# A language-model block on eight cores: the end stage rebuilt, the first tile's receptance mixing moved to GpSimd

## The chip, the cores and the metric

The kernel runs on all eight cores of one Trainium2 chip. Each core has five engines with queues of their own: TensorE (PE; its weight loads are listed apart as PEld), VectorE (DVE), ScalarE (ACT), GpSimd (POOL) and SyncE (SP, which here only issues DMAs). The metric is the device time in microseconds of the slowest core. The program is the same on every core; there is no communication between cores.

## The reference

```python
h = one_hot(x) @ e                                # x: 4 x 512 token ids, e: 8000 x 256
n = layernorm(h)
q, k, v = n @ Wq.T, n @ Wk.T, n @ Wv.T            # 16 heads of 16 channels
h = h + softmax(q k.T / 16) v
n = layernorm(h)
prev = n shifted by one token (zeros ahead of the first)
xr = mu_r * n + (1 - mu_r) * prev;  xk = mu_k * n + (1 - mu_k) * prev
h = h + sigmoid(xr @ W_r.T) * (square(relu(xk @ W_k.T)) @ W_v.T)
```

## The kernel before

A core takes half a sequence: 256 query tokens in two tiles (t = 0, 1) of 128, and the keys of all 512 tokens. The rows of the table are gathered, normalised, transposed and projected. For the softmax, heads go in groups of four: `GROUP` lists eight groups (tile, quarter of the heads) in the order 0 0 1 0 0 1 1 1 by tile, so group 4 is the last of tile 0, and groups 2, 5, 6 and 7 belong to tile 1. A group takes two steps of two heads; there are 16 steps.

In each step TensorE makes scores (`scores_transposed`), ScalarE exponentiates them (L560), and TensorE sums the weighted values of the group before (`weighted_sums`, L940), which also makes the softmax denominators. The sums of a group are copied out of PSUM into `pvT` (`sums_out`: ScalarE L478, or VectorE L710 for groups 4 to 6), transposed back by TensorE (the "oT" task, L962) into the bank `ps_bg`, and divided and added to the residual `h2`. For groups 0, 1, 2 and 5 (`POOLED`) that last part lies on POOL (`normalise`: rden L410, attn L412, h2 L417); for the others on VectorE (`denominators` L648, `weigh` L654, `residual` L663).

The tasks that share `ps_bg` are written out by hand: `SHARED_AT` says after which step each is issued, and every one waits until the one before it has been read. Each engine has its own fixed order of instructions, and engines are tied by semaphores only.

When a tile has all its groups, its second layernorm follows: statistics in two pieces (`statistics`, L639), `norm2_centre` (L719 to L723, which makes `yc`), the power that gives 1/sqrt on POOL (`rstd2_of`, L422), `norm2_scale` (L729, which makes `yn`), two transpositions on TensorE (`transpose_norm2`, L1000), and copies to `ynT` by ScalarE (L506) and VectorE (L714).

Then comes the channel mix, for each tile and in two halves c of the channels. VectorE makes `dT` = previous minus own token (L739), then `xkT` and `xrT` (both by `mixed`, L746). TensorE makes the k products (`key_mixing`, L1007), the receptance products (`receptance`, L1015) and the value products (`value_mixing`, L1023: one piece for tile 0, two for tile 1), with small fillers between them (`keep_warm`, L831). ScalarE does relu (L512) and tanh (L516), VectorE the squares (L755), the gate `(tanh + 1) * values` (L763) and the finish `0.5 * gated + h2` (L769); SP sends three outputs (L317).

The end of VectorE's queue reads, in the before:

```python
denominators(6); weigh(6); residual(6); mix_k(0); denominators(7); statistics(1, 0)
weigh(7); mix_r(0, 0); residual(7); mix_r(0, 1); statistics(1, 1); norm2_centre(1)
square(0); norm2_scale(1); yT_out(1, 1); mix_k(1); mix_r(1, 0); mix_r(1, 1)
gate(0); square(1); finish(0); gate(1); finish(1); gate(2); finish(2)
```

## Time and profile before

| | |
|---|---|
| three runs | 69.78, 69.80, 69.89 us; median 69.80 |
| the profiled execution | 69.28 us |
| its span, slowest core (core 5) | 67.3 us |
| spans of the eight cores | 66.8 to 67.3 us |
| PE busy | 59.9 us (89%), 710 matmul records |
| DVE busy | 46.5 us (69%), 118 instructions |
| ACT busy | 34.3 us (51%), 73 instructions |
| POOL busy | 30.5 us (45%), 63 instructions |
| DMA | 4.96 MB, 74 GB/s in the mean |
| granted TensorE clock | 9 tenths or more in all 40 slices |

All profile lines are of the slowest core. Times are microseconds from the start of the span. A line of the timeline gives start, duration, engine, source line, operation, out<-in, and how many instructions were merged into it (x2); in brackets the idle time before it and who ended that. A merged line's duration is the time in which its instructions ran, and a next line may begin before it ends, since an engine's instructions overlap a little.

### The profile page before, as it was taken

The page shows a single profiled execution, that of the slowest core. Times are in us where ns is not written, and L with a number is a line of the kernel's source. Part 1 is how long each engine was busy: PE and PEld are TensorE (multiplying, and loading weights), DVE is VectorE, ACT ScalarE, POOL GpSimd, SP SyncE. Part 2 cuts the span into 40 slices and gives each one's busy share as a digit, 9 for nine tenths or more (in the row PEclk, how much of TensorE's full clock was granted, in tenths as well). Part 3 has the DMA queues.
Part 4 walks back from the last instruction along what each step waited for, and adds up shares of the span by engine and source line. Part 5 has one row for each costly group of instructions (what it writes and reads, how often), then busy time and mean ns, then how long its engine had stood idle before and what let it go on. Part 6 is the DMA issues. An engine that isn't in the chain of part 4 may idle for free.

```text
span 67.2 us, 1854 instructions; the slowest of 8 cores (66.8 to 67.3 us)
## 1 busy us (share of the span) xinstructions
PE 59.9 (89%) x710; PEld 44.1 (66%) x710; DVE 46.5 (69%) x118; ACT 34.3 (51%) x73; POOL 30.5 (45%) x63
## 2 busy tenths in 40 slices
PE   0899978999999999979999999999999997979930
PEld 0899956989963236555566666666678865858920
DVE  2290199439997696397785787877955858969760
ACT  0160146696364030696586897958778952330400
POOL 5388636428979960202020283838685364030000
PEclk9999999999999999999999999999999999999999
DMA  0688623204899995610441332200000000000022
GB/s 0 95 143 228 148 80 93 74 0 117 190 141 248 179 130 64 181 49 16 107 88 70 46 118 61 104 6 0 11 0 11 0 0 0 0 0 0 0 78 78
DMA packets 5194, 4.96 MB, mean 74 GB/s; under 512 B 978, under 2 KB 4210, under 8 KB 5186
## 3 DMA queue, kind: packets, MB, share of 16 engines
q1 hardware_dynamic: 4578, 3.81, 27.1%
q0 software_dynamic: 320, 0.85, 5.3%
q10 hardware_dynamic: 288, 0.20, 2.3%
q8 instruction: 5, 0.08, 0.5%
q14 instruction: 3, 0.02, 0.1%
HBM read 2.18 MB, written 0.26 MB: 36 GB/s over the span
## 4 chain that ended last, share of the span: by engine, by line
PE 61%; DVE 12%; issue 11%; POOL 4%; ACT 4%; DMA 2%; POOLq 1%; DVEq 0%; ACTq 0%
PE ps_st L920 11%; PE ps_mx L899 10%; PE ps_pv L940 7%; PE ps_st L860 5%; DVE neg_max L630 4%; ACT probs L560 3%; PE ps_st L851 3%; PE ps_mx L851 3%; DVE v_aug L595 3%; DMA id_i<-ids 2%; PE ps_st L841 2%; PE ps_mx L887 2%; PE ps_bg L962 2%; PE ps_bg L851 2%; POOL rden L410 2%
## 5 line engine op out<-in xcount | busy, mean ns | idle before, releaser
L630 DVE TENSOR_REDUCE neg_max<-ps_mx 128x1 f32<-128x512 f32 x32 | 20.8, 684 | 6.5 <-PE ps_mx L899 6.5
L560 ACT ACTIVATE probs<-ps_st 128x1024 f32<-128x1024 f32 x16 | 16.1, 1020 | 2.6 <-PE ps_st L920 2.1
L831 PE MATMUL ps_mx<-ident_b 128*128 128x128 bf16 x110 | 8.6, 253 | 2.4 <-POOL ident_b L327 1.9
L899 PE MATMUL ps_mx<-k_stack,q_stack 96*128 96x512 bf16 (+1 forms) x30 | 9.8, 382 | 0.6 <-DVE neg_max L630 0.4
L831 PEld LDWEIGHTS ps_mx<-ident_b 128*128 128x128 bf16 x110 | 8.2, 117 | 2.6 <-POOL ident_b L327 1.9
L920 PE MATMUL ps_st<-q_stack,k_stack 98*128 98x128 bf16 x128 | 9.6, 220 | 0.0
L920 PEld LDWEIGHTS ps_st<-q_stack,k_stack 98*128 98x128 bf16 x128 | 7.8, 99 | 1.8 <-issue 1.6
L365 POOL CAST m_part<-neg_max 128x4 bf16<-128x4 f32 x8 | 1.5, 186 | 14.6 <-DVE neg_max L630 14.6
L940 PE MATMUL ps_pv<-probs,v_aug 128*32 128x128 f32 x192 | 7.5, 278 | 0.1
L940 PEld LDWEIGHTS ps_pv<-probs,v_aug 128*32 128x32 f32 x192 | 4.6, 109 | 2.6 <-issue 2.0
L899 PEld LDWEIGHTS ps_mx<-k_stack,q_stack 96*128 96x128 bf16 (+1 forms) x30 | 2.8, 96 | 4.2 <-DVE neg_max L630 2.2
L333 POOL DMA_INDIRECT h_all<-e,id_c x4 | 4.1, 1023 | 2.1 <-DVE id_c L592 1.2
L860 PE MATMUL ps_st<-wT,xnT 128*128 128x256 f32 x16 | 4.7, 405 | 0.0
L484 ACT COPY mT<-ps_bg 8x128 bf16<-8x128 bf16 x7 | 1.7, 250 | 5.3 <-PE ps_bg L958 5.3
L410 POOL TENSOR_TENSOR rden<-sums,minus_one 128x4 f32<-128x4 f32 x4 | 4.1, 1021 | 0.6 <-ACT sums L487 0.6
L600 DVE BATCH_NORM_STATS2 stats<-h_all 128x6 f32<-128x256 f32 x4 | 1.7, 423 | 3.1 <-DMA h_all<-e,id_c 3.1
L340 POOL TENSOR_TENSOR rstd<-veps,half 128x1 f32<-128x1 f32 x4 | 2.5, 638 | 2.3 <-DVE veps L604 2.3
L860 PEld LDWEIGHTS ps_st<-wT,xnT 128*128 128x128 f32 x16 | 2.7, 189 | 1.2 <-issue 0.9
L422 POOL TENSOR_TENSOR rstd<-veps,half 128x1 f32<-128x1 f32 x2 | 1.2, 603 | 4.2 <-DVE veps L721 4.2
L616 DVE TENSOR_SCALAR q_masked<-q_part,consts 128x256 bf16<-128x256 bf16 x2 | 3.0, 1523 | 0.0
L962 PE MATMUL ps_bg<-ident,pvT 128*128 128x128 f32 x8 | 2.5, 316 | 0.5 <-ACT pvT L478 0.5
L452 ACT ACTIVATE xn<-xc,rstd 128x256 f32<-128x256 f32 x4 | 2.0, 509 | 1.7 <-POOL rstd L340 1.7
(147 smaller groups left out, 106.3 us busy)
## 6 DMA issues: line engine op xcount, KB each, us to landing
wT<-w SPq DMA_DIRECT2D x6, 256.0 KB, 2.7
k_stack<-k_part SPq DMA_DIRECT2D x9, 128.0 KB, 3.1
q_stack<-q_part SPq DMA_DIRECT2D x10, 64.0 KB, 3.0
k_stack<-k_part POOLq DMA_DIRECT2D x2, 128.0 KB, 3.4
k_stack<-k_part ACTq DMA_DIRECT2D x1, 128.0 KB, 5.6
q_stack<-mT SPq DMA_DIRECT2D x8, 2.0 KB
out<-y SPq DMA_DIRECT2D x1, 128.0 KB, 1.7
out<-y SPq DMA_DIRECT2D x2, 64.0 KB, 1.5
```

The lines of the kernel that those rows point to most:

```text
L333: nc.gpsimd.indirect_dma_start(h_all[:, t, :], None, e, bass.IndirectOffsetOnAxis(ap=id_c[:, t:t + 1], axis=0)).then_inc(gathered[t], 16)
L410: nc.gpsimd.tensor_tensor(rden[:, G, :], heads[:, :, D], minus_one[:], ALU.pow).then_inc(rden_pool, 1)
L560: nc.scalar.activation(probs[:, first:first + PAIR].rearrange("p h t q -> p (h t q)"), ps_st[s % 2][:].rearrange("p h t q -> p (h t q)"), ...
L616: nc.vector.tensor_scalar(q_masked[:, h], q_part[:, 0, 0:2, 0:P], consts[:, MASK0 + h:MASK0 + h + 1], None, ALU.mult).then_inc(masked_read ...
L630: nc.vector.tensor_reduce(neg_max[:, n:n + 1], ps_mx[n % 2][:], AX.X, ALU.max, negate=True).then_inc(mx_reduced, 1)
L831: mm(bank[:, 0:P], ident_b[:], ident_b[:], start=True, stop=True)
L851: last = mm(unit_bank[u][:, tile * P - t0:(tile + 1) * P - t0 + extra], wT[:, m, k, c * P:(c + 1) * P], xnT[:, k, tile * P:(tile + 1) * P ...
L860: last = mm(v_bank[t // 2][:, (t % 2) * C:(t % 2 + 1) * C], xnT[:, c, own(t)], wT[:, WV, c, :], start=(c == 0), stop=(c == NC - 1))
L899: mm(ps_mx[n % 2][:], q_stack[0:rows, head, own(t)], k_stack[0:rows, head, :], start=True, stop=True).then_inc(mx_ready, 1)
L920: last = mm(ps_st[s % 2][:, i, kt, :], k_stack[0:KS + NM, g * GH + h, own(kt)], q_stack[0:KS + NM, g * GH + h, own(t)], start=True, stop=True)
L940: last = mm(pv_bank[G][h * VW:(h + 1) * VW, :], v_aug[:, kt, g * GH + h, :], probs[:, (G % 2) * GH + h, kt, :], start=(kt == 0), stop=(kt ...
L962: last = nc.tensor.transpose(ps_bg[:, 0:P], pvT[:, i % 2, :], ident[:])
```

## The change

- *Four heads at once.* The sums of the last group (7) no longer run as two halves of two heads, each behind its own exponential, but as four parts (one for each quarter of the keys) of all four heads, behind the last exponential. The transposition of the first tile's `yn` stands behind the first of the four parts; the transpositions of groups 6 and 7 stand behind all of them. That of group 7 has columns of its own in the bank and no longer waits for group 6 to be read.
- *One chain.* Groups 6 and 7 (neighbouring heads of tile 1) are divided, added and counted together on VectorE over 128 columns (`last_two_groups`). The two pieces of the statistics of tile 1 are now halves, not three quarters and one.
- *Group 4's transposition* (the last of tile 0) is issued between the second and third quarter of group 5's sums, not behind them.
- *Receptance mixing of tile 0* goes from VectorE's `mixed` to POOL, as a scaling and an addition for each half, ahead of the power for tile 1.
- *Mixing order.* `mix_k` does dT, xkT for one half of the channels and then for the other. `key_mixing` takes both output halves for one input half before the next.
- *Squares of tile 0* go to ScalarE, which also makes `sigmoid` = 0.5 tanh + 0.5 for tile 0. VectorE's gate of tile 0 becomes one product (`gate_whole`), placed ahead of the receptance mixing of tile 1; the addition of `h2` for tile 0 goes to POOL, behind the gate and behind all squares.
- The three outputs have a semaphore each.

```diff
+        oT_bank = (GROUPS - 1) * (ps_bg[:, 0:P],) + (ps_bg[:, P:2 * P],)
...
             for n, (t, cols, _) in enumerate(fv_pieces):
-                sp.wait_ge(y_ready, n + 1)
+                sp.wait_ge(y_ready[n], 1)
...
@@ POOL
+            pool.wait_ge(mu_loaded, 16)
+            for c in range(NC):
+                pool.wait_ge(d_ready, c + 1)
+                nc.gpsimd.tensor_scalar(weighted[:, c, :], dT[:, c, own(0)], mu_c[:, 0, c:c + 1], None, ALU.mult
+                                        ).then_inc(weighted_ready, 1)
+            for c in range(NC):
+                pool.wait_ge(weighted_ready, c + 1)
+                nc.gpsimd.tensor_tensor(xrT[:, c, own(0)], weighted[:, c, :], ynT[:, c, own(0)], ALU.add
+                                        ).then_inc(r_mixed, 1)
             rstd2_of(1)
+
+            pool.wait_ge(gated_ready, 1)
+            pool.wait_ge(squared, NC * NQ)
+            nc.gpsimd.tensor_tensor(y[:, 0, :], gated[:, 0, :], h2[:, 0, :], ALU.add).then_inc(y_ready[0], 1)
@@ ScalarE
             relu_of(0)
+            for c in range(NC):
+                act.wait_ge(relu_done, c + 1)
+                nc.scalar.activation(kaT[:, c, own(0)], relu[:, c, own(0)], ACT.Square).then_inc(squared, 1)
             tanh_of(0)
             yT_out(1, 0)
+            act.wait_ge(tanh_done, 1)
+            nc.scalar.activation(sigmoid[:], tanh[:, 0, :], ACT.Copy, bias=0.5, scale=0.5).then_inc(sigmoid_ready, 1)
             relu_of(1)
@@ VectorE
             def statistics(t, piece):
-                cols = slice(0, (NG - 1) * GH * D) if piece == 0 else slice((NG - 1) * GH * D, C)
-                dve.wait_ge(h2_ready[t], NG - 1 + piece)
+                late = NQ if t else 1
+                edge = (NG - late) * GH * D
+                cols = slice(edge, C) if piece else slice(0, edge)
+                dve.wait_ge(h2_ready[t], NG if piece else NG - late)
...
+            def last_two_groups():
+                t, cols, both = 1, slice(C // 2, C), slice(GROUPS - 2, GROUPS)
+                heads = ps_bg[:, 0:2 * P].rearrange("p (h w) -> p h w", h=2 * GH)
+                ratios = rden[:, both, :].rearrange("p g h -> p (g h)")
+                dve.wait_ge(full["oT"], GROUPS)
+                nc.vector.reciprocal(ratios, heads[:, :, D]).then_inc(rden_ready, 1)
+                dve.wait_ge(rden_ready, len(GROUPS_OF_DVE) - 1)
+                nc.vector.tensor_tensor(attn[:, t, cols].rearrange("p (h d) -> p h d", h=2 * GH), heads[:, :, 0:D],
+                                        ratios.unsqueeze(2).broadcast_to([P, 2 * GH, D]), ALU.mult
+                                        ).then_inc(taken["oT"], 2)
+                dve.wait_ge(taken["oT"], GROUPS)
+                nc.vector.tensor_tensor(h2[:, t, cols], attn[:, t, cols], h_known[:, t, cols], ALU.add
+                                        ).then_inc(h2_ready[t], 2)
...
                                             ALU.subtract).then_inc(d_ready, 1)
-                for c in range(NC):
                     dve.wait_ge(d_ready, NC * t + c + 1)
                     mixed(1, t, c, xkT, k_mixed)
...
+            def gate_whole(n):
+                t, cols, bank = fv_pieces[n]
+                dve.wait_ge(sigmoid_ready, 1)
+                dve.wait_ge(fv_full, n + 1)
+                nc.vector.tensor_tensor(gated[:, t, cols], sigmoid[:], bank, ALU.mult).then_inc(gated_ready, 1)
...
-            denominators(GROUPS - 2)
-            weigh(GROUPS - 2)
-            residual(GROUPS - 2)
             mix_k(0)
-            denominators(GROUPS - 1)
             statistics(1, 0)
-            weigh(GROUPS - 1)
-            mix_r(0, 0)
-            residual(GROUPS - 1)
-            mix_r(0, 1)
+            last_two_groups()
             statistics(1, 1)
             norm2_centre(1)
-            square(0)
             norm2_scale(1)
             yT_out(1, 1)
             mix_k(1)
+            gate_whole(0)
             for c in range(NC):
-                mix_r(1, c)
-            gate(0)
+                mixed(0, 1, c, xrT, r_mixed)
             square(1)
-            finish(0)
             gate(1)
@@ TensorE
-            def key_mixing(t, i):
+            def key_mixing(t):
                 for c in range(NC):
                     pe.wait_ge(k_mixed, NC * t + c + 1)
-                    last = mm(fk_bank[t][i], wT[:, WF, c, i * P:(i + 1) * P], xkT[:, c, own(t)],
-                              start=(c == 0), stop=(c == NC - 1))
-                last.then_inc(fk_full, 1)
+                    for i in range(NC):
+                        last = mm(fk_bank[t][i], wT[:, WF, c, i * P:(i + 1) * P], xkT[:, c, own(t)],
+                                  start=(c == 0), stop=(c == NC - 1))
+                        if c == NC - 1:
+                            last.then_inc(fk_full, 1)
...
+                at_end = SHARED_AT[s, END]
                 for kt in sums:
                     weighted_sums(G - 1, kt)
+                    if kt == 1 and s == STEPS_OF * LAST[0] + 4:
+                        for kind, i in at_end:
+                            shared(kind, i)
+                        at_end = ()
...
-            for pair in range(STEPS_OF):
-                for kt in range(NT):
-                    weighted_sums(GROUPS - 1, kt, range(pair * PAIR, (pair + 1) * PAIR))
-                    if pair == 0 and kt == 1:
-                        for kind, i in SHARED_AT[STEPS, END]:
-                            shared(kind, i)
-                        transpose_norm2(0)
-            for kind, i in SHARED_AT[STEPS + STEPS_OF, MIDDLE]:
+            for kt in range(NT):
+                weighted_sums(GROUPS - 1, kt)
+                if kt == 0:
+                    transpose_norm2(0)
+            for kind, i in SHARED_AT[STEPS, END] + SHARED_AT[STEPS + STEPS_OF, MIDDLE]:
                 shared(kind, i)
```

## Rows read from the trace of the kernel before

**Rows 1.** The chain of waits in order of time, its end: start, us, what.
```profile
61.37 0.45 PE ps_st L831 x8
...
64.19 0.30 DVE gated L763
```

**Rows 2.** The timeline of all engines, 46 to 58 us.
```profile
50.43 1.08 PE L940 MATMUL ps_mx<-probs,v_aug 128*32 128x128 f32 x32
...
53.22 1.04 ACT L560 ACTIVATE probs<-ps_st 128x1024 f32<-128x1024 f32 x1
...
54.00 0.35 DVE L729 TENSOR_SCALAR yn<-yc,rstd 128x256 f32<-128x256 f32 x1 [0.34 <-POOL rstd L422]
...
54.80 0.20 PEld L1000 LDWEIGHTS ps_mx<-ident,yn 128*128 128x128 f32 x2
...
55.17 1.09 PE L940 MATMUL ps_st<-probs,v_aug 128*32 128x128 f32 x24
...
55.27 0.44 ACT L506 COPY ynT<-ps_mx 128x128 f32<-128x128 f32 x2 [0.82 <-PE ps_mx L1000]
...
55.62 0.29 POOL L412 TENSOR_TENSOR attn<-sums,rden 128x64 f32<-128x64 f32 x1
...
56.05 0.38 POOL L417 TENSOR_TENSOR h<-attn,h_known 128x64 f32<-128x64 f32 x1
...
56.35 0.27 ACT L478 COPY pvT<-ps_st 128x128 f32<-128x128 f32 x1 [0.64 <-issue]
56.73 0.14 PEld L962 LDWEIGHTS ps_bg<-ident,pvT 128*128 128x128 f32 x1 [0.74 <-issue]
...
57.10 0.18 DVE L648 RECIPROCAL rden<-ps_bg 128x4 f32<-128x4 f32 x1 [0.25 <-PE ps_bg L962]
```

**Rows 3.** The timeline of all engines, 53 to 67.5 us.
```profile
58.23 0.22 DVE L639 BATCH_NORM_STATS2 stats<-h 128x6 f32<-128x64 f32 x1
...
58.45 1.10 PE L1015 MATMUL ps_mx<-wT,xrT 128*128 128x256 f32 x4
...
58.96 0.59 POOL L422 TENSOR_TENSOR rstd<-veps,half 128x1 f32<-128x1 f32 x1 [2.52 <-DVE veps L721]
...
60.06 0.20 PEld L1000 LDWEIGHTS ps_st<-ident,yn 128*128 128x128 f32 x2 [0.57 <-DVE yn L729]
...
60.75 0.48 DVE L739 TENSOR_TENSOR dT<-ynT 128x128 f32<-128x128 f32 x2
...
61.15 0.61 DVE L746 SCALAR_TENSOR_TENSOR xkT<-dT,mu_c,ynT 128x128 f32<-128x128 f32 x2
...
61.68 0.61 DVE L746 SCALAR_TENSOR_TENSOR xrT<-dT,mu_c,ynT 128x128 f32<-128x128 f32 x2
...
62.50 0.73 PEld L1015 LDWEIGHTS ps_st<-wT,xrT 128*128 128x128 f32 x4
```

**Rows 4.** VectorE's groups by shape, 45 to 67 us: count, busy us, mean ns.
```profile
L755 DVE TENSOR_TENSOR kaT<-relu 128x128 f32<-128x128 f32 x4 | 1.1, 288 | 0.2 <-ACT relu L512 0.2
...
L763 DVE SCALAR_TENSOR_TENSOR gated<-tanh,ps_mx 128x256 f32<-128x256 f32 x1 | 0.4, 414 | 0.0
```

**Rows 5.** POOL's groups by shape, the whole span.
```profile
L353 POOL TENSOR_TENSOR q_rest<-q_full,q_part 128x256 f32<-128x256 f32 x2 | 1.3, 674 | 0.0
...
L396 POOL TENSOR_SCALAR halo_centred<-halo_h,halo_mv,consts 1x256 f32<-1x256 f32 x1 | 1.2, 1232 | 0.0
...
L353 POOL TENSOR_TENSOR k_rest<-k_full,k_part 128x512 f32<-128x512 f32 x1 | 1.2, 1166 | 0.0
...
L327 POOL TENSOR_SCALAR_AFFINE_SELECT ident<-ident 128x128 f32<-128x128 f32 x1 | 0.3, 282 | 0.2 <-POOL ident_b L324 0.2
```

**Rows 6.** The instructions of line 739: ns least/median/most, first and last start.
```profile
L739 DVE TENSOR_TENSOR dT<-ynT x4: 280/283/385, 55.7 to 60.9; 128x128 f32<-128x128 f32 x4
```

**Rows 7.** The timelines of VectorE and of POOL from 14 and 10 us on.
```profile
16.43 2.27 DVE L616 TENSOR_SCALAR q_masked<-q_part,consts 128x256 bf16<-128x256 bf16 x1
...
17.45 1.16 POOL L345 TENSOR_TENSOR k_rest<-k_full,k_part 128x512 f32<-128x512 f32 x1
```

More of the change, by code:

```diff
@@ L157, in build @@
         relu, kaT = sb("relu", [P, NC, TQ]), sb("kaT", [P, NC, TQ])
+        sigmoid, weighted = sb("sigmoid", [P, C]), sb("weighted", [P, NC, P])
         tanh, gated, y = sb("tanh", [P, NQ, C]), sb("gated", [P, NQ, C]), sb("y", [P, NQ, C])
@@ L224, in build @@
         fr_full, tanh_done = sem("fr_full"), sem("tanh_done")
-        fv_full, gated_ready, y_ready, out_done = sem("fv_full"), sem("gated_ready"), sem("y_ready"), sem("out_done")
+        fv_full, gated_ready, y_ready, out_done = sem("fv_full"), sem("gated_ready"), sems("y_ready", 3), sem("out_done")
+        sigmoid_ready, weighted_ready = sem("sigmoid_ready"), sem("weighted_ready")
         kinds = ("mT", "oT", "halo_s", "halo_pT", "halo_sums", "halo_row", "halo_col")
@@ L240, in operands @@
             return tensors[0][:, c, t0:t0 + n], tensors[1][:, c, :, t0:t0 + n], tensors[2][:, c, t0:t0 + n]
-        PV_DONE = [NT * (G + 1) for G in range(GROUPS - 1)] + [NT * (GROUPS - 1 + STEPS_OF)]
+        PV_DONE = [NT * (G + 1) for G in range(GROUPS)]
         def own(t):
@@ L747, in mixed @@
                                                ynT[:, c, own(t)], ALU.mult, ALU.add).then_inc(done, 1)
-            def mix_r(t, c):
-                mixed(0, t, c, xrT, r_mixed)
             def square(t):
@@ L769, in finish @@
                 nc.vector.scalar_tensor_tensor(y[:, t, cols], gated[:, t, cols], 0.5, h2[:, t, cols],
-                                               ALU.mult, ALU.add).then_inc(y_ready, 1)
+                                               ALU.mult, ALU.add).then_inc(y_ready[n], 1)
             for n in range(AHEAD):
@@ L954, in shared @@
                     before, j = tasks[n - 1]
-                    pe.wait_ge(taken[before], j + 1)
+                    if (kind, i) != ("oT", GROUPS - 1):
+                        pe.wait_ge(taken[before], j + 1)
                 if kind == "mT":
@@ L961, in shared @@
                     pe.wait_ge(pvT_ready, i + 1)
-                    last = nc.tensor.transpose(ps_bg[:, 0:P], pvT[:, i % 2, :], ident[:])
+                    last = nc.tensor.transpose(oT_bank[i], pvT[:, i % 2, :], ident[:])
                 if kind == "halo_s":
@@ L1081, in _ @@
                         shared(kind, i)
+                at_end = SHARED_AT[s, END]
                 for kt in sums:
                     weighted_sums(G - 1, kt)
+                    if kt == 1 and s == STEPS_OF * LAST[0] + 4:
+                        for kind, i in at_end:
+                            shared(kind, i)
+                        at_end = ()
                 for n in maxima[2:]:
                     scores_for_max(n)
-                values_after((s, 3))
-                for kind, i in SHARED_AT[s, END]:
+                for kind, i in at_end:
                     shared(kind, i)
-            for pair in range(STEPS_OF):
-                for kt in range(NT):
-                    weighted_sums(GROUPS - 1, kt, range(pair * PAIR, (pair + 1) * PAIR))
-                    if pair == 0 and kt == 1:
-                        for kind, i in SHARED_AT[STEPS, END]:
-                            shared(kind, i)
-                        transpose_norm2(0)
-            for kind, i in SHARED_AT[STEPS + STEPS_OF, MIDDLE]:
+            for kt in range(NT):
[3 more added lines that the diff above has]
+            for kind, i in SHARED_AT[STEPS, END] + SHARED_AT[STEPS + STEPS_OF, MIDDLE]:
                 shared(kind, i)
-            for i in range(NC):
-                key_mixing(0, i)
+            key_mixing(0)
             keep_warm(8, st_bank[3])
@@ L1105, in _ @@
             keep_warm(8, st_bank[3])
-            for i in range(NC):
-                key_mixing(1, i)
+            key_mixing(1)
             receptance(1)
```

## The prediction

> **What bounds the kernel now.** I read the chain of waits first, from its end. It runs back through the products of the second token tile on TensorE [rows 1]: fillers (L831), k products, then receptance products, and after them the gating on VectorE. So TensorE's queue sets the last five microseconds, and it starts them when the second tile's normalised rows arrive. Next I read the timeline of 50 to 58 us on all engines, to see what makes those rows late. There the softmax sums of the last head group run in two halves of two heads [rows 2], ScalarE copies them out, TensorE transposes them back, and VectorE divides, adds the residual and takes statistics. The reader should see that from the reciprocal at 57.10 [rows 2] to the power on POOL at 58.96 [rows 3] everything is one line on VectorE, with foreign work inside it, and that POOL is idle before that power. Last I read the end of VectorE's queue [rows 3], then the groups by shape for prices [rows 4, 5], and the places where VectorE and POOL overlap [rows 6, 7].
>
> The sum is made against this execution: 69.28 us, a span of 67.3 on its core, so 1.98 lie around it, and I take them as unchanged. The median of the runs is 69.80, 0.52 above the profiled one; I add the difference of the sum to the median.
>
> **The change part by part.**
>
> *Transposition of group 4 amid group 5's sums.* The 32 matmul records of these sums take 1.08 us from 50.43 [rows 2]; going after half of them, the transposition comes 0.5 earlier, and the first tile's scaling (yn, 54.00 to 54.35) moves to about 53.5. That alone pays nothing at its end: the transposition of yn now stands behind a first quarter of the last group's sums, and these wait for the last exponential, which ends at 53.22 + 1.04 = 54.26 [rows 2]. That wait is what is late next.
>
> *Four heads at once.* In the before, 24 records of two heads take 1.09 us, as long as 32 records of four heads (1.08) [rows 2]. So four heads cost 0.27 a quarter instead of 0.36. Start: 54.26 plus 0.10 (a ScalarE copy that ends at 56.62 releases a weight load at 56.73 [rows 2]) = 54.36. The transposition of yn follows at 54.63 instead of 54.80. The remaining three quarters start 0.37 later as now (54.80 to 55.17), at 55.00, and end at 55.81; ScalarE's copy follows by 0.09 (56.26 to 56.35), at 55.90 instead of 56.35. That is 0.45 gained, and the last transposition's result is at VectorE 0.75 after that, at 56.65 instead of 57.10 [rows 2]. The separate column range for it takes one wait away that is never late, and costs nothing.
>
> *First tile's mixing on VectorE.* The copies of ynT move with the transposition, from 55.27 to 55.10 [rows 2], the first ends at 55.37. Now dT and xkT alternate, and each xkT waits for its own dT: dT 0.28, xkT 0.35, dT 0.28, xkT 0.35 with about 0.04 between dependent ones, and 0.2 for the two additions of POOL that they meet (below). The last xkT ends near 56.75 (now 56.85), the statistics of half a tile behind it near 56.98, so the reciprocal starts at 56.9, not at the 56.65 that TensorE would allow. Half of that gain is lost in VectorE's queue.
>
> *One chain for the last groups.* Reciprocal 0.18 + 0.04; weighting and residual over 128 columns at 0.29 each (the 128x128 product in [rows 4]) + 0.03 each; so statistics start at 57.76. I add 0.10 for POOL, which makes 57.86. From there to the power the before takes 58.96 - 58.23 = 0.73 [rows 3] with 64 columns; with 128 columns 0.79, an estimate from the same product's slope. The power starts at 58.65 instead of 58.96: **0.31 earlier.**
>
> *Receptance mixing on POOL.* Two scalings and two additions of 128x128, queued ahead of that very power. POOL is free at 56.43 [rows 2]. An addition: 0.67 for 256 columns and 1.17 for 512 [rows 5] give 0.43 for 128. No row is a one-scalar scaling. From below, a mask fill of 128x128 takes 0.28; from above, a scaling with two scalars over 256 columns takes 1.23, which with a fixed part of 0.18 makes 0.71 for 128. I take 0.55, nearer to the same opcode. Line: 56.43 + 1.10 + 0.86 + 0.1 for meetings = 58.5 (57.9 to 58.9 by the bounds). It just clears 58.65. The receptance products of the first tile then start at 58.55 instead of 58.45 and are through, 1.1 later, at 59.65, just before the transposition of the second tile needs TensorE (60.06 - 0.31 = 59.75 [rows 3]). If the line ends later, both the power and these products go with it, one for one.
>
> *The meeting of POOL and VectorE.* One dT takes 385 ns where the others take 280 to 283 [rows 6], and it is the one that starts at 55.67 while POOL weights group 5 (55.62 to 55.91 [rows 2]). Both read two tensors. That is 0.10 for a POOL operation of 64 columns. A VectorE scaling of bf16 data was worse off: it took 2.27 us from 16.43, until POOL's subtraction of 17.45 to 18.61 was done [rows 7]. The Trainium skill, "SBUF — State Buffer", section "Who interferes with whom", says that an instruction of VectorE with two SBUF inputs contends with a POOL instruction that reads SBUF, and that whoever is second is blocked altogether. The 0.10 here is less than the 0.24 that was left of POOL's operation; the 2.27 agrees. By the rule the residual would be held to the end of a POOL operation, and the sum would be some 0.3 higher. I take 0.10 and keep the rest as a rival.
>
> *ScalarE's squares and sigmoid.* Two squares at 0.27 (a 128x128 copy [rows 2]) lie between the first tile's relu and its tanh, which waits for receptance anyway; one pass over twice as many columns, under 0.54 by the same row, lies between the ynT copy and the second relu, which waits for the k products. Cover gone, each would delay the second tile's copy by its own length. They free VectorE of 0.5 us behind yc, but yn waits for the power there, so nothing is gained.
>
> *The second tile's mixing.* This is where the change costs. Now dT, dT, xkT, xkT, xrT, xrT run without a dependent neighbour: 60.75 to 62.29, start to start 0.20 (60.75 to 61.15 for two) and 0.265 (61.15 to 61.68) [rows 3]. TensorE starts receptance at 62.50, bound by its own k products. After: dT +0, xkT +0.32, dT +0.58, xkT +0.90, then the whole gate (0.41 long for 256 columns [rows 4], 0.33 until the next starts) at +1.17, xrT at +1.50 and +1.76, end +2.10: 62.86 on the old clock. Receptance starts at 62.91, **0.41 later**, and with it both value products, the tanh and the gate at 64.19. The earlier first half of the k products gains nothing, since fillers hold TensorE until 61.8 [rows 1].
>
> *The finish of the first tile on POOL.* VectorE loses an operation in a gap. POOL adds 128x256 (0.67) behind the last square, so that transfer leaves some 0.5 later, near 64.3, still a microsecond before the last one. Nothing is queued on POOL behind it; on SP the second output waits for it in order but is ready only later. The separate semaphores cost nothing there.
>
> Sum: -0.31 + 0.41 = **+0.1 us**: 69.4 for a profiled execution like this one, 69.9 for the median.
>
> **The rivals.**
> 1. *Forecast, 69.9 (69.65 to 70.15), chance 0.45.* For it: the two terms are each read off queues; they cancel nearly.
> 2. *POOL's line holds up VectorE, 70.2 to 70.8, chance 0.22.* If the residual is blocked for one POOL addition it ends 0.3 later, the power starts at 58.95, and the gain is gone: +0.4. If it is kept out until the line ends at 58.4, it ends at 58.7 and the power starts at 59.5: +1.0. A scaling of 0.71 has a like effect, 58.9. Speaks for it: the 2.27; against it: only 0.10 on the dT. By the skill's rule this would be the outcome.
> 3. *Faster: POOL short and without harm, 69.6 and below, chance 0.28.* Place: 56.4 to 58.5 on POOL. If the scalings cost 0.3 the line ends by 58.0, the first tile's mixing is 0.2 quicker and the residual 0.1; the power starts at 58.35 or before, 0.6 earlier, and +0.41 leaves -0.2. It decides from a power at 58.40 on. The closer VectorE is to TensorE's 56.65, the more there is: 69.4 at best.
> 4. *The output transfer of the first tile ends last.* It would have to leave a microsecond later still; 0.05, with all else, to the slow side.
>
> **Numbers.** Within 0.2% (0.14 us) a measurement of this kernel can't tell a change from none. Of case 1, 0.24 lies within it, 0.14 above, 0.07 below; of case 3, 0.25 below and 0.03 within; cases 2 and 4 are slower. That makes 0.32, 0.27 and 0.41. Cases of both signs hold much, so the range reaches from 69.3 to 70.6, with about 0.1 left out on each side.
>
> **What would show it.** Right: the last group's sums start 0.1 behind the last exponential and take near 1.4 with the transposition inside; the power of the second tile starts near 58.65 on this clock; POOL's four operations are back to back from 56.4 to 58.5; and receptance of the second tile starts 0.4 later after that tile's first dT than now (2.15 instead of 1.75), held by VectorE. Wrong: a power before 58.4, or after 58.9, or receptance of the second tile not held by the mixing.

## Result and profile after

The changed kernel takes **71.37 us** (median of 6 executions, 71.20 to 72.19) against 69.94 (69.78 to 71.02) of the kernel before on the same chip: ratio **1.0192, 95% interval [1.0141, 1.0242]**. The forecast was 69.9, the range 69.3 to 70.6. The ratios in this document leave out the executions that count as slow (one die over 1% longer than the other at a lower granted clock, or over 1.5% above the fastest of the same kernel), while the medians hold all.

The profiled execution took 71.42 us. The program is the same on all cores, and so are its steps: five stretches between instructions that both kernels have differ by at most 0.05 us from core to core. They are bounded by the start of group 5's sums, the last exponential, the reciprocal of the last groups, the second tile's power on POOL, VectorE's copy of that tile's transposition, the last finish, and the span's end.

| us | sums to exp. | to reciprocal | to power | to copy | to finish | together | finish to end |
|---|---|---|---|---|---|---|---|
| before | 2.79 | 3.88 | 1.86 | 1.58 | 4.49 | 14.60 | 2.27 |
| after | 3.03 | 3.72 | 1.82 | 1.60 | 4.97 | 15.14 | 2.26 (core 3: 3.75) |

The columns are distances between starts of these instructions. So the order of work accounts for +0.54 of the +1.43. The first half of it is in the timeline of the kernel after, core 3 (start, length, engine and line; its clock stands 0.04 behind that of [rows 2]):

```profile
50.47 0.65 PE L972 MATMUL ps_mx<-probs,v_aug 128*32 128x128 f32 x16
...
51.05 0.33 PE L995 MATMUL ps_bg<-ident,pvT 128*128 128x128 f32 x1
...
51.31 0.65 PE L972 MATMUL ps_mx<-probs,v_aug 128*32 128x128 f32 x16
...
51.88 1.07 PE L952 MATMUL ps_st<-q_stack,k_stack 98*128 98x128 bf16 x16
...
53.50 1.04 ACT L576 ACTIVATE probs<-ps_st 128x1024 f32<-128x1024 f32 x1
...
54.60 0.43 PE L972 MATMUL ps_st<-probs,v_aug 128*32 128x128 f32 x8 [0.16 <-ACT probs L576]
...
55.32 0.86 PE L972 MATMUL ps_st<-probs,v_aug 128*32 128x128 f32 x24
...
56.30 0.27 ACT L494 COPY pvT<-ps_st 128x128 f32<-128x128 f32 x1 [0.43 <-issue]
...
56.61 0.14 PEld L995 LDWEIGHTS ps_bg<-ident,pvT 128*128 128x128 f32 x1 [0.36 <-ACT pvT L494]
```

Group 5's sums, 1.08 us in one piece before [rows 2], now run from 50.47 to 51.96 with the transposition between. The last scores are queued behind them on TensorE, and the last exponential, on which everything after depends, starts 0.24 later. From the exponential on the new order does gain: the last transposition starts 56.61 - 53.50 = 3.11 after it, against 56.73 - 53.22 = 3.51 [rows 2].

The second half, from 56.8 on (answers to [rows 3]), same core:

```profile
56.87 1.29 POOL L443 TENSOR_SCALAR weighted<-dT,mu_c 128x128 f32<-128x128 f32 x2
...
57.22 0.19 DVE L688 RECIPROCAL rden<-ps_bg 128x8 f32<-128x8 f32 x1
...
57.51 0.29 DVE L690 TENSOR_TENSOR attn<-ps_bg,rden 128x128 f32<-128x128 f32 x1
...
57.91 0.29 DVE L694 TENSOR_TENSOR h<-attn,h_known 128x128 f32<-128x128 f32 x1
...
58.13 0.82 POOL L447 TENSOR_TENSOR xrT<-weighted,ynT 128x128 f32<-128x128 f32 x2
58.23 0.29 DVE L662 BATCH_NORM_STATS2 stats<-h 128x6 f32<-128x128 f32 x1
...
59.04 0.61 POOL L425 TENSOR_TENSOR rstd<-veps,half 128x1 f32<-128x1 f32 x1
...
59.10 1.10 PE L1050 MATMUL ps_mx<-wT,xrT 128*128 128x256 f32 x4 [0.79 <-POOL xrT L447]
...
60.85 0.28 DVE L777 TENSOR_TENSOR dT<-ynT 128x128 f32<-128x128 f32 x1
...
61.44 0.28 DVE L777 TENSOR_TENSOR dT<-ynT 128x128 f32<-128x128 f32 x1
...
62.02 0.41 DVE L797 TENSOR_TENSOR gated<-sigmoid,ps_mx 128x256 f32<-128x256 f32 x1
...
62.35 0.61 DVE L783 SCALAR_TENSOR_TENSOR xrT<-dT,mu_c,ynT 128x128 f32<-128x128 f32 x2
...
63.08 0.73 PEld L1050 LDWEIGHTS ps_st<-wT,xrT 128*128 128x128 f32 x4 [0.40 <-issue]
...
63.66 0.72 POOL L453 TENSOR_TENSOR y<-gated,h 128x256 f32<-128x256 f32 x1 [4.01 <-DVE kaT L789]
```

The reader should see the whole gate at 62.02 ahead of xrT: receptance of the second tile starts 2.23 after the first dT, against 1.75 before [rows 3]. The chain of waits, where TensorE alone led to the gating [rows 1], now has VectorE's xrT in it (same core, start and length):

```profile
62.44 0.54 DVE xrT L783 x2
63.11 1.10 PE ps_st L1050 x4
64.21 0.46 PE ps_st L1058 x4
```

The other +0.9 is in none of these stretches. The view of the DMA queues shows where to look: cut to the time behind the last instruction (68.3 to 72 us, core 0 of the kernel after; the first row's digits are 40 equal slices) there is one transfer:

```profile
DMA  0000000000000000000000060000000000000000
...
q8 instruction: 1, 0.02, 1.6%
```

The queue "q8 instruction" moves code in packets of 16 KB (five of them, 0.08 MB, in the kernel before). They come while TensorE works through its program, at 8 to 11 us and at about 29, 38, 48 and 53. That the code is TensorE's is shown by the runs below that change TensorE's program alone, and with it the place of the sixth packet. The kernel before has no sixth in its profile, on any core. The kernel after has one on all eight: behind the span's end by 2.2 to 2.3 us on seven, and at 66.8 us on core 3, amid the output, whose last stretch is 3.75 instead of 2.26. The Trainium skill, "Advanced Engine Details and Errata", section "ISA Cache", gives code lines of 16 KB, 256 instructions; the size of these packets agrees. TensorE's built program has 1496 instructions before, 1493 after.

### The profile page after: what moved, and what is told of

It reads as the page before. It is cut to its first block, busy times and chain, and to the rows that moved or that the text cites. A ratio compares the mean times of both kernels' runs of the same rounds, so it can differ in the third digit from the quotient of the medians.

```text
span 68.1 us, 1853 instructions; the slowest of 8 cores (67.1 to 69.4 us)
## 1 busy us (share of the span) xinstructions
PE 59.9 (88%) x710; PEld 43.6 (64%) x710; DVE 45.2 (66%) x110; ACT 34.9 (51%) x76; POOL 33.6 (49%) x68
## 3 DMA queue, kind: packets, MB, share of 16 engines
HBM read 2.18 MB, written 0.26 MB: 36 GB/s over the span
## 4 chain that ended last, share of the span: by engine, by line
PE 60%; DVE 14%; issue 9%; POOL 7%; ACT 4%; DMA 3%; POOLq 0%; DVEq 0%; ACTq 0%
PE ps_st L952 11%; PE ps_mx L931 10%; PE ps_pv L972 7%; PE ps_st L892 5%; DVE neg_max L651 4%; ACT probs L576 3%; PE ps_st L883 3%; PE ps_mx L883 3%; DMA id_i<-ids 3%; DVE v_aug L616 3%; PE ps_st L873 2%; PE ps_mx L919 2%; POOL weighted L443 2%; PE ps_bg L995 2%; PE ps_mx L972 2%
## 5 line engine op out<-in xcount | busy, mean ns | idle before, releaser
L343 POOL TENSOR_TENSOR rstd<-veps,half 128x1 f32<-128x1 f32 x4 | 2.6, 638 | 2.6 <-DVE veps L625 2.6
L462 ACT ACTIVATE h_known<-h_all,known 128x256 f32<-128x256 f32 x2 | 0.9, 500 | 4.1 <-DMA h_all<-e,id_c 4.1
```

Source lines behind the costliest of these rows:

```text
L343: nc.gpsimd.tensor_tensor(rstd[:, t:t + 1], veps[:, t:t + 1], half[:], ALU.pow).then_inc(ln1_rstd, 1)
```

## Experiments

Two causes had to be sized: the order of work, and what lies outside it (the code transfer, Theory A of several expectations below). "Outside" is the time of an execution less the span of its slowest core: 1.98 in the profile of the kernel before, 1.91 to 2.99 in its executions beside the runs below, 2.05 to 3.20 in the kernel after. In the profiles of all seventeen kernels it goes with the place of the sixth transfer: it is 1.80 to 1.97 in the twelve in which no core has one behind its last instruction, and 2.46 to 3.02 in four of the five in which some core has. The fifth is the kernel after, with 2.05, whose slowest core has the transfer amid its output instead. What the profiles can't show is the transfer in executions that were not profiled; there it is inferred from the time.

**POOL's line ahead of the power** (rival 2). The edit puts the power ahead of POOL's four mixing operations, and the first tile's receptance and tanh later, so that nothing waits in a circle:

```diff
+            rstd2_of(1)
             pool.wait_ge(mu_loaded, 16)
...
-            rstd2_of(1)
...
-            tanh_of(0)
             yT_out(1, 0)
+            tanh_of(0)
...
-            receptance(0)
...
             keep_warm(8, st_bank[3])
+            receptance(0)
+            pe.wait_ge(tanh_done, 1)
             key_mixing(1)
```

> The changed kernel with POOL's receptance mixing of the first tile behind the second tile's power instead of ahead of it, and the products that need it moved behind the first tile's value products. The end is later by about a microsecond by that, which is not the question; the question is the 1.82 us from the reciprocal to the power. Theory 1 (POOL's two-tensor operations hold up the weighting and the residual by 0.06 to 0.1 each, and the queue of POOL the power by under 0.1): 1.65 to 1.72. Theory 2 (POOL is no hindrance, VectorE's chain itself takes that long over 128 columns): 1.80 to 1.85.

Measured: 72.17 us in one execution, since the first tile's receptance products now come behind its value products; the stretch in question is 1.82, as in the kernel after. Its timeline, core 0:

```profile
57.17 0.19 DVE L688 RECIPROCAL rden<-ps_bg 128x8 f32<-128x8 f32 x1
57.47 0.29 DVE L690 TENSOR_TENSOR attn<-ps_bg,rden 128x128 f32<-128x128 f32 x1
57.86 0.29 DVE L694 TENSOR_TENSOR h<-attn,h_known 128x128 f32<-128x128 f32 x1
...
58.99 0.59 POOL L425 TENSOR_TENSOR rstd<-veps,half 128x1 f32<-128x1 f32 x1 [2.15 <-DVE veps L759]
...
60.78 0.87 POOL L448 TENSOR_TENSOR xrT<-weighted,ynT 128x128 f32<-128x128 f32 x2
60.82 0.56 DVE L777 TENSOR_TENSOR dT<-ynT 128x128 f32<-128x128 f32 x1
```

With POOL idle, weighting and residual start at the same distances to within 0.01 (0.30 and 0.39) and last 0.29, as beside POOL's scalings. So POOL held nothing up there. Where its additions do meet a dT (60.82), that takes 0.56 instead of 0.28, longer by less than the 0.4 or so that were left of the first addition (0.87 for the two from 60.78).

**Gate behind the mixing.** In the kernel after:

```diff
-            gate_whole(0)
             for c in range(NC):
                 mixed(0, 1, c, xrT, r_mixed)
+            gate_whole(0)
```

> The changed kernel with the gate of the first tile behind the receptance mixing of the second tile on VectorE instead of ahead of it. Theory 1 (the gate and the alternating order hold the second tile's receptance products): from that tile's copy to the last finish 4.97 goes down to 4.6 to 4.7 us, 0.3 less, and the time by 0.3. Theory 2 (the products of TensorE bind there anyway): no change, 4.97. The sixth transfer of code stays as it was.

Measured: copy to finish 4.64 instead of 4.97, on all cores; 70.68 us (70.50 to 71.46), ratio to before 1.0127 [1.0052, 1.0203]. The timeline, core 0:

```profile
61.38 0.61 DVE L783 SCALAR_TENSOR_TENSOR xrT<-dT,mu_c,ynT 128x128 f32<-128x128 f32 x2
61.91 0.41 DVE L797 TENSOR_TENSOR gated<-sigmoid,ps_mx 128x256 f32<-128x256 f32 x1
62.11 0.73 PEld L1050 LDWEIGHTS ps_st<-wT,xrT 128*128 128x128 f32 x4
```

The gate's place is worth 0.33. TensorE no longer waits for VectorE there. The median fell by more, 0.69, but the tail varied (outside 1.81 to 3.18), so 0.33 is the number to keep.

**Group 5's sums in one piece.** In the kernel after:

```diff
-                    if kt == 1 and s == STEPS_OF * LAST[0] + 4:
+                    if kt == NT - 1 and s == STEPS_OF * LAST[0] + 4:
```

> The changed kernel with the transposition of group 4 behind all of group 5's sums, as in the kernel before. Theory 1 (to break the sums costs TensorE a second emptying of its array, and nothing at the first tile's end is won by it): from the start of group 5's sums to the last exponential 3.03 goes back to 2.79 us, and the time falls by 0.24. Theory 2 (the earlier transposition pays for itself further on, since the scaling of the first tile would be late again): the 0.24 comes back as a later transposition of yn, and the time stays.

Measured: sums to exponential 2.79 again, the other stretches as in the kernel after. The timeline, core 0:

```profile
49.80 1.08 PE L972 MATMUL ps_mx<-probs,v_aug 128*32 128x128 f32 x32
...
50.97 1.06 PE L952 MATMUL ps_st<-q_stack,k_stack 98*128 98x128 bf16 x16
...
52.58 1.04 ACT L576 ACTIVATE probs<-ps_st 128x1024 f32<-128x1024 f32 x1
```

The scores start 1.17 behind the sums (1.41 with the transposition between). That is 0.24; but the time fell by 1.6, to 69.77 (69.62 to 70.82), 1.0012 [0.9975, 1.0049]. The rest went with the sixth code transfer: only one core of eight has one now, ahead of its end, and outside is 1.83 to 2.60 in nine executions of ten (3.22 in the other). The count of instructions is unchanged, so the count alone doesn't decide it.

**Length of TensorE's program, first attempts.** Five waits on a semaphore long satisfied, at the end of the kernel after (1496 instructions, as before):

```diff
             value_mixing(2)
+            for _ in range(5):
+                pe.wait_ge(ident_ready, 2)
```

> The changed kernel with a few waits that are long satisfied at the very end of TensorE's queue, so that TensorE has as many instructions as in the kernel before (1496 instead of 1493). Theory A: the changed kernel pays about 1 us outside its schedule for a sixth 16 KB transfer of code, because TensorE's stream ends at another place against a 16 KB block; then the sixth transfer goes and the time falls by about 1 us, to 70.3 to 70.5. Theory B: the sixth transfer is without effect, or belongs to another engine; then the time stays at 71.2 to 71.5. The work between the sums of group 5 and the last finish stays at 15.1 us by both.

Measured: 70.40 us (70.21 to 70.44), 1.0102 [1.0027, 1.0176]. All five stretches are as in the kernel after. The time fell as Theory A has it, but not for its reason. The sixth transfer didn't go: it came at 64.0 to 64.6 us on all eight cores. Outside fell to 1.78 to 1.84 in every execution, and finish to end rose to 2.6 to 3.3: core 0's first output, 1.7 us from issue to landing in the profile page of the kernel after, took

```profile
q8 instruction: 1, 0.02, 3.1%
...
out<-y SPq DMA_DIRECT2D x1, 128.0 KB, 3.2
```

Three instructions fewer in the kernel before (the wait for the weights only once):

```diff
             def key_mixing(t, i):
-                pe.wait_ge(w_loaded[WF], 16)
+                if (t, i) == (0, 0):
+                    pe.wait_ge(w_loaded[WF], 16)
```

> The kernel before, without three repeated waits on TensorE (for a weight that was waited for already), so that TensorE has as many instructions as in the changed kernel (1493). The schedule is that of before. Theory A (the place at which TensorE's code ends costs about 1 us): a sixth 16 KB transfer of code shows up behind the end, and the time rises by about 1 us to 70.7 to 71.0, with the same 14.6 us from the sums of group 5 to the last finish. Theory B: no sixth transfer, 69.7 to 70.0.

Measured: 69.55 (69.38 to 70.47), 0.9995 [0.9947, 1.0042]; the five stretches as before; a sixth transfer at 63.9 to 64.6 on four cores, with 2.6 to 2.8 from finish to end there against 2.3 on the others; outside 1.77 to 1.85. No rise: 1493 instructions don't make the loss by themselves.

**Shorter program, at its start.** 40 of the fillers at the start replaced by 10 of 512 columns, 60 instructions less (1433 after, 1436 before; in these runs the wide filler reads the identity, repeated four times, in place of `k_part`); in the third kernel three parts of the change are undone as well (sums in one piece, gate late, both dT of the second tile ahead of both xkT):

```diff
-            keep_warm(WARMING, ps_mx[1])
+            keep_warm(WARMING - 40, ps_mx[1])
+            keep_warm_wide(10, ps_mx[1])
```

> The changed kernel, with 40 of the 98 fillers ahead of the first transposition replaced by 10 of four times the width, so that TensorE's stream is 60 instructions shorter (1433) and ends well within a 16 KB block of code. The work from group 5's sums on is the same, 15.14 us. Theory A (the excess of the changed kernel over its schedule's 0.54 is the sixth 16 KB transfer of code, which falls at or behind the end since TensorE's stream ends at a block's edge): no core has a sixth transfer, the last finish is followed by 2.27 us on every core, and the time falls from 71.4 to 70.3 to 70.5. Theory B (the excess has another cause, and the transfer only accompanies it): 71.0 or more.

> The kernel before with the same shorter TensorE stream (1436 instead of 1496 instructions): what the wide fillers do by themselves. Theory A: the kernel before had no sixth transfer of code on any core, so there is nothing to lose: 69.7 to 70.0 and 14.60 us from group 5's sums to the last finish. Theory B (the wide fillers or the place of the blocks change something else, such as the clock or the first stages): another time by more than 0.2, and a changed span ahead of the first exponential.

> The changed kernel without the split of group 5's sums, with the first tile's gate behind the second tile's receptance mixing, with that tile's mixing in the order of before (both differences, then both products), and with the shorter TensorE stream. Theory 1 (split, gate and order are what the schedule lost: 0.24, 0.33 and 0.15, and four heads at once with one chain is a gain of 0.2): 14.4 us from group 5's sums to the last finish, 0.2 under the kernel before, 69.6 to 69.7. Theory 2 (with these gone, POOL's line ahead of the power or the products on TensorE take up the gain): 14.6 or more, 69.8 or more.

Measured, in that order: 71.08 us (70.27 to 74.07), 1.0185 [1.0106, 1.0264]; 71.75 (69.97 to 72.28), 1.0306 [1.0235, 1.0377]; 70.5 (70.2 to 71.1), 1.0107 [1.0046, 1.0169]. The stretches came as expected (15.14, 14.60, and 14.43 with the three parts undone), outside was 1.77 to 1.88 and no sixth transfer appeared. But the first five transfers moved, single cores lost clock, and cores needed 21.6 to 22.8 us from their first exponential to group 5's sums (21.6 to 21.8 in the two kernels before and after). As times these three say nothing of the tail.

A smaller cut, 12 fillers or 24 instructions, in all three kernels, and the third with none:

```diff
-            keep_warm(WARMING, ps_mx[1])
+            keep_warm(WARMING - 12, ps_mx[1])
```

> The kernel after with 12 of the 98 filler products at the start left out: TensorE's stream is 24 instructions shorter, and nothing else is changed. Theory A (what the schedule does not account for, some 0.9 to 1.0 us, is a sixth 16 KB transfer of TensorE's code, which the stream reaches with its last instructions): no sixth transfer on any core, the stretches from group 5's sums to the last finish as in the kernel after (15.14), 2.26 from there to the end on every core, slowest span about 67.9, time 69.8 to 70.1, ratio to before 0.999 to 1.007. Theory B (the transfer or the time has to do with the late stretch itself and not with the length of the stream): the sixth transfer still there behind the end or in the output, 71.2 to 71.5. If the moved edges of the earlier transfers disturb the first stage instead, the spans of the cores spread by over 0.5 us at the first exponential.

> The kernel before with 12 of the 98 filler products left out, for the same stream length. Theory A: stretches as in the kernel before (14.60, 2.26), no sixth transfer; 69.1 to 69.4 in nearly all executions, ratio 0.990 to 0.997, since part of the executions of the kernel before pay for the sixth transfer too. Theory B: the median of before, ratio 0.998 to 1.002.

> The same three parts undone, and 12 filler products fewer (1469 instructions). Theory A: 14.43 for the stretches, no sixth transfer on any core, 2.26 to the end; time 68.9 to 69.2, ratio to before 0.986 to 0.994. Theory B: as the run with the full stream, within 0.2%.

> The kernel after with three parts undone, the stream's length kept (1493 instructions): group 5's sums unbroken, the gate's product behind the second tile's two mixings for the receptance, and that tile's differences both ahead of its key mixings. By the stretches: 2.79, 3.72, 1.82, 1.60 and 4.50, sum 14.43, 0.17 below the kernel before. Theory A: time 69.0 to 69.3 where the sixth transfer stays away (ratio 0.988 to 0.998), 70.0 to 70.6 where it comes as in the kernel after. Theory B (schedule alone counts): 0.994 to 0.998.

| us | median (range) | ratio | outside | executions with a core's clock at 0.976 or below |
|---|---|---|---|---|
| after, 12 fewer | 70.70 (69.80 to 71.30) | 1.005 [1.0004, 1.0097] | 1.77 to 1.85 | 7 of 12 |
| before, 12 fewer | 70.42 (69.07 to 71.96) | 0.9984 [0.9941, 1.0026] | 1.76 to 1.86, one 2.96 | 11 of 14 |
| parts undone, 12 fewer | 69.94 (68.86 to 71.20) | 0.9929 [0.9885, 0.9972] | 1.76 to 1.86 | 8 of 12 |
| parts undone | 69.74 (69.17 to 70.16) | 0.9979 [0.9945, 1.0013] | 1.76 to 3.04 | 0 of 12 |

Outside fell as Theory A has it, with one exception: in the execution of 2.96, which is the profiled one, core 4 has a sixth transfer 1.9 us behind its end, in a program that is 24 instructions shorter. The medians of the shortened kernels lie above their forecasts, since the shorter start went with a lost clock on a core in most executions. The third kernel with its full program fell between the two cases of its expectation, with a transfer behind the end on two cores of its profile. The table by stretches of the kernel before with 12 fewer, core 4 (the eighth column is the granted clock), shows one loss of clock:

```profile
34.00:35.00 1.00, 0.37 (x1) 0.14 (x2) 0.00 (x0) 0.91 (x1) 0.33 (x2) 0.80 0.62 188
35.00:36.00 1.00, 1.00 (x10) 0.40 (x12) 0.74 (x2) 0.00 (x0) 0.00 (x0) 0.50 0.17 66
36.00:37.00 1.00, 1.00 (x27) 0.93 (x20) 0.55 (x1) 0.00 (x0) 0.00 (x0) 0.50 0.00 0
37.00:38.00 1.00, 1.00 (x18) 0.66 (x11) 0.00 (x0) 0.41 (x2) 0.00 (x0) 0.50 0.00 0
38.00:40.00 2.00, 2.00 (x34) 1.36 (x32) 1.29 (x2) 1.36 (x3) 0.03 (x1) 1.00 0.12 26
```

and TensorE's timeline of that core says what it did before the clock fell to 1.2 GHz: it sat 0.79 us waiting for a transfer of k_stack, and the sums behind it took 1.94 us instead of some 1.08.

```profile
34.63 1.01 PE L899 MATMUL ps_mx<-k_stack,q_stack 96*128 96x512 bf16 x2 [0.79 <-DMA k_stack<-k_part]
35.58 1.94 PE L940 MATMUL ps_pv<-probs,v_aug 128*32 128x128 f32 x32
```

A wait like this one is not enough, though: two cores of the kernel with the parts undone and 60 instructions less waited 0.93 and 1.07 us for k_stack at the same place and kept the full clock. The other profile with a loss, that of the third kernel with 12 fewer, shows it at another place, right behind the shortened fillers (core 4; two lines of the table by stretches, then TensorE's timeline):

```profile
11.00:12.00 1.00, 1.00 (x11) 0.84 (x9) 0.93 (x5) 0.58 (x2) 0.65 (x1) 0.72 0.06 12
12.00:13.00 1.00, 1.00 (x7) 1.00 (x6) 0.42 (x2) 0.85 (x3) 0.65 (x1) 0.50 0.79 214
...
1.92 6.24 PE L867 MATMUL ps_mx<-ident_b 128*128 128x128 bf16 x86 [1.92 <-POOL ident_b L330]
10.34 0.44 PE L877 MATMUL ps_st<-ident,xn 128*128 128x128 f32 x2 [2.18 <-ACT xn L468]
...
11.83 1.08 PE L887 MATMUL ps_bg<-xnT,wT 128*128 128x128 f32 x4
```

The fillers ran out at 8.16, TensorE sat idle for 2.18 us until the normalised rows came, and the clock fell to 1.2 GHz a microsecond after work began again; four products that take 0.68 us on core 0 took 1.08.

**Shorter program, at its end.** The same 24 instructions, taken where nothing early moves: two fillers of 512 columns in place of eight of 128, at both places behind 57 us.

```diff
-            keep_warm(8, st_bank[3])
+            keep_warm_wide(2, st_bank[3])
...
-            keep_warm(8, st_bank[3])
+            keep_warm_wide(2, st_bank[3])
```

> The kernel after with two filler products of 512 columns in place of eight of 128, at both places behind 57 us: 24 instructions of TensorE fewer, all before them where they were. Theory A (the sixth 16 KB transfer of code, reached by the last instructions, is what lies outside the schedule): no sixth transfer on any core, the stretches as in the kernel after (15.14 and 2.26), the time outside the slowest span 1.75 to 1.9 in every execution, full granted clock on every core, 69.6 to 70.1, ratio to before 0.996 to 1.003. Theory B (the stream's length at its end is beside the point): 71 and more, sixth transfer there.

> The same in the kernel before. Theory A: its stretches unchanged (14.60 and 2.26), outside 1.75 to 1.9 against 1.91 to 2.98, 69.0 to 69.4, ratio 0.989 to 0.995. Theory B: 0.998 to 1.002.

> The same in the kernel with the three parts undone: 14.43 and 2.26, outside 1.75 to 1.9. Theory A: 68.8 to 69.2, ratio to before 0.986 to 0.993, 0.17 below the kernel before with the same fillers, and with that clearly faster than both kernels. Theory B: as the same kernel with the long stream, 0.9979.

| us | median (range), 12 each | ratio | stretches | outside |
|---|---|---|---|---|
| after, wide late | 69.76 (69.41 to 70.10) | 1.0016 [0.9985, 1.0047] | 15.14 | 1.76 to 1.83 |
| before, wide late | 69.20 (68.95 to 69.82) | 0.9956 [0.9922, 0.9990] | 14.60 | 1.77 to 2.12 |
| parts undone, wide late | **69.13** (68.76 to 69.63) | 0.9926 [0.9895, 0.9957] | 14.43 | 1.76 to 1.85 |

The kernel before took 69.72 there. No core of the three profiles has a sixth transfer, and no core's mean clock is below 0.98 in any of the 36 executions. Behind the end of core 0 of the first (67.9 to 72 us):

```profile
DMA packets 0, 0.00 MB, mean 0 GB/s; under 512 B 0, under 2 KB 0, under 8 KB 0
```

This sizes the two causes. Against the kernel before that ran beside it, the kernel after stood at +1.43 and stands at +0.04 once its program is 24 instructions shorter at the end: the tail was worth 1.39 there. The kernel before gains 0.52 by the same edit (its outside, up to 2.12, went less low than the 1.75 to 1.9 expected). The difference, 0.87, is the tail's part of the result, and 69.76 - 69.20 = 0.56 is that of the order of work, where the stretches say 0.54. By the ratios in place of the medians the whole is 1.34, the tail 0.92 and the order of work 0.42; their intervals are 0.2 to 0.35 us wide to each side. So the 0.54 is known from the stretches, and the tail is 0.9 to within some 0.3.

The third kernel is faster than the kernel before by 0.7%, clear of its interval. It undoes the three parts that cost, keeps the others, and shortens the end. By the stretches the parts kept are worth 0.17 together (14.43 against 14.60). The time against the kernel before with the same fillers, 69.13 to 69.20, is too close to show it.

## Why the prediction was wrong, step by step

Forecast +0.1, measured +1.43. The miss of 1.33 is 0.44 in the order of work, by the stretches, and about 0.9 in the tail.

- **"1.98 lie around it, and I take them as unchanged"**: this step failed most, by about 0.9. It treated the time outside the span, and with it the end of the program, as a constant. It was not one even for the kernel before (1.91 to 2.99), and in the kernel after a sixth transfer of code came behind the end on seven cores and amid the output on the eighth.
- **Group 4's transposition, "pays nothing at its end", costed at nothing**: failed by 0.24. I followed the first tile's scaling, which moved, and not what is queued behind the sums on TensorE: the scores of the last exponential. The sums with the transposition inside last 0.24 longer than sums and transposition in a row, and all of it reaches the exponential.
- **Four heads at once**: right within 0.04. The reciprocal was forecast 0.20 nearer to the exponential and came 0.16 to 0.17 nearer; as forecast, VectorE's queue and not TensorE set it (0.61 from the weight load at 56.61 to the reciprocal, 0.37 before [rows 2]). TensorE's own gain was smaller than forecast: the last group's sums with the transposition inside took 1.58, from 54.60 to 56.18, not near 1.4. VectorE's queue hid that.
- **One chain**: forecast 0.11 nearer, measured 0.04 (1.82 against 1.86). The residual starts 0.40 behind the weighting, not 0.32, and not because of POOL, for which the sum had 0.10: with POOL idle it is 0.39. With 0.24 of the split before it, the power stood where it stood before (59.00 on the clock of [rows 3], against 58.96), not at 58.65; after 58.9 was the prediction's own sign of being wrong.
- **POOL's mixing**: the additions were sized right, the scalings too short: 655 ns, not 550, near the upper bound of 710. By shape, core 3 (count, busy, mean ns):

```profile
L443 POOL TENSOR_SCALAR weighted<-dT,mu_c 128x128 f32<-128x128 f32 x2 | 1.3, 655 | 0.0
...
L447 POOL TENSOR_TENSOR xrT<-weighted,ynT 128x128 f32<-128x128 f32 x2 | 0.8, 433 | 0.0
...
L453 POOL TENSOR_TENSOR y<-gated,h 128x256 f32<-128x256 f32 x1 | 0.7, 723 | 4.0 <-DVE kaT L789 4.0
```

  The line ended at 58.95 instead of 58.5, just ahead of a power that was itself late. Most of that is its start: on the clock of [rows 2] POOL was free at 56.83 and not at 56.43, since group 5's division there started 0.26 later, behind the split, and its product and addition took 0.36 and 0.47 in place of 0.29 and 0.38. Receptance of the first tile started at 59.10, and its end met the second tile's transposition; power to copy rose by 0.02, no more.
- **The meeting of POOL and VectorE** (rival 2): not seen on VectorE. The residual reads two tensors beside POOL's second scaling and takes 0.29, as without POOL. Nor did the first tile's mixing pay the 0.2 that the prediction names for it (and that its own sum leaves out: 55.37 and 1.34 for the four operations make 56.71): each dT took 0.29 and each xkT 0.35. It was POOL that waited there, 0.36 and 0.47 for a product and an addition that take 0.29 and 0.32 in the three groups before. The Trainium skill, "SBUF — State Buffer", section "Who interferes with whom", has such a contention for an instruction with two SBUF inputs; a trace agrees where an addition of POOL meets a dT (0.56 for 0.28), which the change doesn't bring about on the path, and the residual's 0.29 does not.
- **The second tile's mixing**: right, +0.48 for +0.41; receptance 2.23 behind the first dT, forecast 2.15. The gate is 0.33 of it by experiment, as forecast; the rest, 0.14 to 0.15, is the alternation of dT and xkT (4.64 to 4.50 in the kernel with the three parts undone).
- **Squares, sigmoid and POOL's finish at nothing**: right. The first output goes out at 64.4, the last finish starts at 65.62.
- **The rivals**: none of them happened. The outcome, a longer tail, was not among them, and the range's upper end, 70.6, rested on rival 2.

Left open: what decides when the transfer comes. The count of instructions doesn't, and that the program ends at the edge of a 16 KB block, as Theory A has it, is not shown. Programs of 1493 instructions had it behind the end on seven cores (after), on six (gate late), on two (parts undone), not at all on seven (sums in one piece), or ahead of the end on four (the kernel before, shortened by three); one of 1472 had it behind the end on one. The time outside also varies where none is seen: 1.77 to 2.12 in the kernel before with the shorter end. That the long executions of the kernel before have it too is inferred from their time outside the span; the one profile of it shows none.

## What to carry to other kernels

Look at the code queue's last packet and at the time outside the span before calling that time fixed: if a packet comes with the end of a long program or behind it, a few instructions less at its end (24 here), not at its start, may be worth more than the schedule. An instruction put amid another group's work can cost what is queued behind that group on the same engine, here 0.24, whatever its own result gains. On an engine that issues in order, an operation that nobody waits for yet belongs behind those that another engine waits for; here that was 0.33 us for one gate.

## What the runs showed of the hardware

- A transfer of TensorE's code at the program's end can cost a microsecond or more. With one behind the last instruction of some core, the time outside the span was 2.46 to 3.02 us in four profiles, against 1.80 to 1.97 in the twelve with none there. Beside the output it delays the landing: 3.2 instead of 1.7 us for core 0's first output with the five waits, and 3.75 instead of 2.26 from finish to end on core 3 of the kernel after.
- With twelve filler products fewer at the start, a core's mean granted clock was 0.976 or below in 26 of 38 executions; in the kernel before, run beside them, that was so in one of 34. The two profiles with such a core show a clock of 0.50 for some three microseconds: from 11.4 us, behind fillers that ran out 2.18 us before the next work, and from 34.6, behind a wait of 0.79. Similar or longer waits at that second place, 0.93 and 1.07 us, left the clock at full on other cores, so what decides there is not shown.
